# The band mask of a windowed attention's second pass: products on TensorE replaced by a GpSimd selection

## The chip, the cores and the metric

One Trainium2 chip, one of its cores. The metric is the device time of one execution in microseconds. Names of engines: PE is TensorE (PEld its weight loads), DVE is VectorE, ACT is ScalarE, POOL is GpSimd, SP is the engine that issues most DMAs.

## The reference

Four layers follow one another on x of 8 x 256 tokens by 256: a windowed attention, a routed layer with 16 experts, a linear attention, and a top-2 layer with 8 experts. The change lies in the first, which has 16 heads of depth 16 and no projections. Keys and values are both the context.

```
q = heads(layernorm(x)); k = v = heads(ctx)
scores = einsum('bhcid,bhcjd->bhcij', q_c, k_c)        # chunks of 128 queries, keys of 3 chunks
band = abs(j - w - i) <= w                             # w = 128
scores = where(band & (key in range), scores, big_neg)
out = einsum('bhcij,bhcjd->bhcid', softmax(scores), v_c)
x = x + tanh(g_xattn[0]) * out
```

A sequence has 256 tokens, two chunks. So a query meets both key blocks of 128: its own wholly, the other cut along a diagonal.

## The kernel before

The first attention works in 16 units, one for each batch entry and each half of the heads (8 heads). Each engine runs the function `step(n)` for n from -2 to 18 by its own hand-written order, and the engines are tied by counting semaphores. Step n holds three ages of unit: unit n+2 is prepared, unit n goes through the first pass, unit m = n-2 through the second. Steps 3 to 14 are a loop of four steps, run three times; a step is the same in it and outside it, but for some loads and projections in the first steps.

Preparation of u = n+2: PE transposes the normalised queries and the context (`split_transposes`), ACT, DVE (the residue, `res`) and POOL cut the numbers into bf16 terms (`parts`), SP writes them to scratch memory (L187) and loads them back as `q6` and `k6` (L198), in a layout of six terms of 16 rows.

First pass, unit n: for each of its 8 heads (`pass1`, two heads for each of the four turns u of PE's step) two products give scores of 128 queries by 256 keys (L488), and after each a product of `ident` with `low` or `upp` adds -1e30 to the block that the band cuts (L490). DVE reduces each head to the maximum of each query (`heads`, L423). Scores have two buffers, so head h waits until head h-2 is reduced. POOL cuts the maxima into three bf16 terms (`mp`, L268 to L274), PE transposes them (`max_transposes`), ACT copies them (`mts`, L359), and SP copies them into three more rows of `q6` (L177).

Second pass, unit m: the product has keys on the partitions, and the maxima are subtracted by the three rows (`pass2`, L506). Here too each of the four products of a turn is followed by a mask product (L508). ACT takes the exponential of two heads at once (`exps`, L327, 128 x 1024), and writes it to SBUF (`pexp`). The value products (`values`, L518, f32, four heads at a time in 32 columns each) also give the sum of the weights, by a column of ones in `v32`. There are two groups of 16 products for each unit, `values(m, 0)` and `values(m, 1)`. ACT copies each result (`evac`), PE transposes it (`out_transposes`, L526), DVE divides by the sum and adds to x (`norm`).

In PE's step the turns u = 0 to 3 each hold two heads of `pass1`, then `pass2(m, u)`. After them come: at u=0 `values(m-1, 1)` and then `split_transposes(n+2)`; at u=1 `out_transposes(m-1, 1)`; at u=2 `values(m, 0)`, and `max_transposes(n-1)` ahead of the turn; at u=3 `out_transposes(m, 0)`. DVE's step is: `norm(m-1, 0)`, heads 0 to 2, residue, head 3, `norm(m-1, 1)`, heads 4 to 7. ACT's: exponential 0, `evac(m-1, 1)`, `parts`, `mts`, exponentials 1 and 2, `evac(m, 0)`, exponential 3, two normalisations of queries. POOL's: `mp`, `parts`, copy to `cu`, copy to `v32`.

After its steps POOL sets constants and takes the reciprocal roots for the next layer norm (`next_pool`, four groups); DVE's part of it (`next_dve`) is spread over steps 15 to 18 already. A barrier of all engines ends the attention.

Of the kernel before, what the change touches and what calls it, by code (L numbers as in the profile page):

```python
# [8 lines left out]
ALU = mybir.AluOpType  # L9
AX = mybir.AxisListType  # L10

P = 128
# [4 lines left out]
NU = 2 * B  # L17
TERMS = 6
KR = TERMS * DH
KM = KR + 3  # L20
# [75 lines left out]
def attention(nc, top, a, K):  # L96

    x_sb, ctx_sb, gates, identf = K["x"], K["ctx"], K["gates"], K["identf"]
    next_dve, next_pool, _, _ = K["ln_b"]
    x, ctx_in, g_x, g_f = a["x"], a["ctx_1024"], a["g_xattn"], a["g_ffn"]  # L100
    with ExitStack() as ctx:
        sb = lambda n, s, d: ctx.enter_context(nc.sbuf_tensor("a_" + n, s, d))
        ps = lambda n, s, d: ctx.enter_context(nc.psum_tensor(n, s, d))
        sem = top
# [37 lines left out]
        s_s1, s_mx, s_mp, s_mt, s_mte = sem("s_s1"), sem("s_mx"), sem("s_mp"), sem("s_mt"), sem("s_mte")  # L142
        s_s2, s_e, s_pv, s_oe, s_ot, s_n = (sem(n) for n in ("s_s2", "s_e", "s_pv", "s_oe", "s_ot", "s_n"))
        s_xw, s_zr, s_nm = sem("s_xw"), sem("s_zr"), sem("s_nm")
# [62 lines left out]
        def _(e):  # L207
# [42 lines left out]
            copy_ctx(Unit(0))  # L250

            def step(n):
                if n.reg is None and n.c == -1:
                    e.wait_ge(s_cx[1], 16)
# [7 lines left out]
                if m.valid():  # L262

                    r = m.mod(2)
                    src = nm[:, r].rearrange("p h c -> p c h")
                    wait(e, s_mx, m.times(HU, HU))
                    wait(e, s_mt, (m - 2).times(1, 1))
                    e.tensor_copy(mp[:, r, :, 0, :], src).then_inc(s_mp, 1)  # L268
                    wait(e, s_mp, m.times(4, 1))
                    e.tensor_tensor(mres[:], src, mp[:, r, :, 0, :], ALU.subtract).then_inc(s_mp, 1)  # L270
                    wait(e, s_mp, m.times(4, 2))
                    e.tensor_copy(mp[:, r, :, 1, :], mres[:]).then_inc(s_mp, 1)
                    wait(e, s_mp, m.times(4, 3))
                    e.tensor_tensor(mp[:, r, :, 2, :], mres[:], mp[:, r, :, 1, :], ALU.subtract).then_inc(s_mp, 1)  # L274
                u = n + 2
                if u.prepared():
# [5 lines left out]
                    e.tensor_tensor(pr[:, 4, :], res[:, 0:S], pr[:, 2, :], ALU.subtract).then_inc(s_p3, 1)  # L282
                    e.tensor_tensor(pr[:, 1, :], res[:, S:2 * S], pr[:, 3, :], ALU.subtract).then_inc(s_p3, 1)
                if (n + 2).prepared() and not first:
                    copy_ctx(n + 3)
                if n.valid():
                    r = n.mod(4)
# [4 lines left out]
                if n.reg is None and n.c in STATISTICS_AT:  # L292
                    rsqrt(STATISTICS_AT[n.c])
            over_units(e, step, -2, NU)

            e.memset(K["zeros"][:], 0.0).then_inc(s_zr, 1)
            e.memset(K["onesb"][:], 1.0).then_inc(s_zr, 1)
            e.memset(K["tri"][:], 1.0).then_inc(s_zr, 1)
            e.memset(K["onesf"][:], 1.0).then_inc(s_zr, 1)
            e.wait_ge(s_zr, 4)  # L300

            e.affine_select(out=K["tri"][:], in_=K["tri"][:], compare_op=ALU.is_gt, fill=0.0, base=0,
                            pattern=[[1, P]], channel_multiplier=-1).then_inc(s_zr, 1)
            e.wait_ge(s_zr, 5)
            next_pool(e)

        @block.scalar
        def _(e):
# [21 lines left out]
            def step(n):  # L330
# [6 lines left out]
                if m.valid():  # L337
                    exps(m, 0)
                if (m - 1).valid():
                    evac(m - 1, 1)  # L340
                if u.prepared():
                    wait(e, s_tt, u.times(1, 1))
                    if u.reg is not None or u.c >= 2:
# [3 lines left out]
                    e.activation(parts[:, u.mod(2), 0:6:5, :], M[:].rearrange("p (s t) -> p s t", s=2),  # L347
                                 ACT.Copy).then_inc(s_p1, 1)
                if n.reg is None and n.c == 0:
                    normalise(n + 3)  # L350
# [108 lines left out]
        def _(e):  # L459
# [34 lines left out]
            def pass2(m, u):  # L494
# [7 lines left out]
                for a in range(2):  # L502
                    h = 2 * u + a
                    for c in range(2):
                        o = 1 - c
                        e.matmul(S2[u % 2][:, a, c, :], k6[0:KM, r, h, P * c:P * c + P], q6[0:KM, r, h, :],  # L506
                                 start=True, stop=True)
                        i = e.matmul(S2[u % 2][:, a, c, P * o:P * o + P], ident[:], (low if c == 0 else upp)[:],  # L508
                                     start=False, stop=True, skip_group_check=True)
                i.then_inc(s_s2, 1)  # L510

            def values(m, g):
                wait(e, s_e, m.times(4, 2 * g + 2))
                wait(e, s_v, m.times(1, 1))
# [14 lines left out]
            def step(n):  # L529
# [4 lines left out]
                for u in range(4):  # L534
                    if u == 2 and (n - 1).valid():
                        max_transposes(n - 1)
                    if n.valid():
                        pass1(n, 2 * u)
                        pass1(n, 2 * u + 1)
                    if m.valid():  # L540
                        pass2(m, u)
                    if u == 0 and (m - 1).valid():
                        values(m - 1, 1)
                    if u == 0 and (n + 2).prepared():
                        split_transposes(n + 2)
                    if project is not None and n.c < 0 and u == 0:
# [7 lines left out]
                    if u == 1 and (m - 1).valid():  # L554
                        out_transposes(m - 1, 1)
                    if u == 2 and m.valid():
                        values(m, 0)
                    if u == 3 and m.valid():
# [1693 lines left out]
```

## Time and profile before

| | |
|---|---|
| median of 3 timed runs | 822.12 us (814.87 to 823.66) |
| the profiled execution | 808.97 us, span of its instructions 807.3 us |
| mean granted clock of TensorE | 0.967 of full speed |
| busy in the span | PE 717.8, PEld 595.8, DVE 378.3, ACT 318.0, POOL 337.4 us |

The profile is of one execution. "Busy" sums what an engine's instructions cover. Ends of matmuls are modelled and overlap the next one, so the start of the next instruction tells more than a duration. In a timeline a row is a run of like instructions: start, length, engine, line, operation, output and input, count, and in brackets the idle time ahead of it with what the profile takes for its cause.

### The profile page before, as it was taken

The page shows a single profiled execution, that of the slowest core. Times are in us where ns is not written, and L with a number is a line of the kernel's source. Part 1 is how long each engine was busy: PE and PEld are TensorE (multiplying, and loading weights), DVE is VectorE, ACT ScalarE, POOL GpSimd, SP SyncE. Part 2 cuts the span into 40 slices and gives each one's busy share as a digit, 9 for nine tenths or more (in the row PEclk, how much of TensorE's full clock was granted, in tenths as well). Part 3 has the DMA queues.
Part 4 walks back from the last instruction along what each step waited for, and adds up shares of the span by engine and source line. Part 5 has one row for each costly group of instructions (what it writes and reads, how often), then busy time and mean ns, then how long its engine had stood idle before and what let it go on. Part 6 is the DMA issues. An engine that isn't in the chain of part 4 may idle for free. (4 is left out here: it accounts for less than half of the span.)

```text
span 807.3 us, 16614 instructions
## 1 busy us (share of the span) xinstructions
PE 717.8 (89%) x5329; PEld 595.8 (74%) x5329; DVE 378.3 (47%) x1097; ACT 318.0 (39%) x854; POOL 337.4 (42%) x453
## 2 busy tenths in 40 slices
PE   5778999998788999995788985799999999999994
PEld 2446676665366999995666653599999999999994
DVE  3468777776555744534878857121212222121220
ACT  4325666666514333330556530232233322332231
POOL 5133333332216655342356421644455444554332
PEclk9989999999999999998999867999999999999998
DMA  4965665665397799823344436356563443354311
GB/s 143 218 135 124 130 119 120 120 125 129 125 363 244 268 372 354 293 74 117 41 72 60 117 131 205 86 143 182 138 162 59 100 102 61 68 144 130 68 23 14
DMA packets 146834, 114.61 MB, mean 142 GB/s; under 512 B 50465, under 2 KB 138188, under 8 KB 146762
## 3 DMA queue, kind: packets, MB, share of 16 engines
q1 hardware_dynamic: 136490, 100.59, 45.4%
q0 software_dynamic: 10272, 13.13, 7.8%
q8 instruction: 37, 0.61, 0.3%
q14 instruction: 35, 0.29, 0.1%
HBM read 153.02 MB, written 24.40 MB: 220 GB/s over the span
## 5 line engine op out<-in xcount | busy, mean ns | idle before, releaser
L1010 ACT ACTIVATE e_hT<-e_HP,e_col 128x128 f32<-128x128 f32 x312 | 88.9, 368 | 185.7 <-PE e_HP L976 185.7
L976 PEld LDWEIGHTS e_HP<-e_rT,w_up 128*128 128x128 f32 x1248 | 145.3, 192 | 4.0 <-DVE e_rT L1022 2.1
L976 PE MATMUL e_HP<-e_rT,w_up 128*128 128x128 f32 x1248 | 145.8, 275 | 1.6 <-DVE e_rT L1022 1.6
L988 PE MATMUL e_Y<-w_down,e_hT 128*128 128x256 f32 x624 | 141.0, 379 | 0.0
L988 PEld LDWEIGHTS e_Y<-w_down,e_hT 128*128 128x128 f32 x624 | 115.6, 190 | 14.2
L1065 POOL DMA_INDIRECT out<-e_yo,d_table x39 | 63.1, 1618 | 126.4 <-DVE e_yo L1035 115.2
L423 DVE TENSOR_REDUCE a_nm<-S 128x2 f32<-128x512 f32 x128 | 83.5, 684 | 40.9 <-PE S L490 40.0
L1022 DVE TENSOR_SCALAR e_rT<-e_T,e_col 128x128 f32<-128x128 f32 x78 | 28.4, 406 | 118.4 <-PE e_T L965 118.4
L327 ACT ACTIVATE a_pexp<-S 128x1024 f32<-128x1024 f32 x64 | 64.7, 1016 | 31.8 <-PE S L508 31.2
L1032 DVE TENSOR_TENSOR e_yo<-e_Y,e_b2b 128x256 f32<-128x256 f32 x39 | 16.6, 425 | 109.5 <-PE e_Y L988 109.5
L488 PE MATMUL S<-a_k,a_q 96*128 96x256 bf16 x256 | 51.9, 279 | 11.6 <-DMA a_k<-scr 7.6
L796 PEld LDWEIGHTS e_HP<-e_rT,w_up 128*128 128x128 f32 x512 | 59.5, 192 | 2.2 <-DVE e_rT L849 1.5
L796 PE MATMUL e_HP<-e_rT,w_up 128*128 128x128 f32 x512 | 60.0, 275 | 1.0 <-DVE e_rT L849 1.0
L837 ACT ACTIVATE e_hT<-e_HP,e_col 128x128 f32<-128x128 f32 x128 | 36.3, 368 | 58.6 <-PE e_HP L796 58.6
L808 PE MATMUL e_Y<-w_down,e_hT 128*128 128x256 f32 x256 | 57.7, 379 | 0.0
L506 PE MATMUL S<-a_q,a_k 99*128 99x256 bf16 x256 | 51.3, 277 | 2.9 <-DMA a_q<-a_mts 2.1
L808 PEld LDWEIGHTS e_Y<-w_down,e_hT 128*128 128x128 f32 x256 | 47.5, 190 | 5.8
L1053 POOL DMA_INDIRECT e_rows<-rows,d_table x39 | 40.4, 1036 | 22.9 <-issue 22.9
L488 PEld LDWEIGHTS S<-a_k,a_q 96*128 96x128 bf16 x256 | 25.3, 99 | 26.9 <-DVE a_nm L423 16.4
L1058 POOL DMA_INDIRECT e_gate<-gate,d_table x39 | 39.3, 1007 | 11.9 <-issue 11.9
L881 POOL DMA_INDIRECT y<-e_yo,b_table x16 | 16.7, 1045 | 55.3 <-DVE e_yo L856 54.8
L280 POOL CAST a_parts<-a_res 128x512 bf16<-128x512 f32 x17 | 10.4, 610 | 67.7 <-DVE a_res L435 67.7
(337 smaller groups left out, 1224.3 us busy)
## 6 DMA issues: line engine op xcount, KB each, us to landing
w_up<-L_ffn_w_in SPq DMA_DIRECT2D x39, 1024.0 KB
w_down<-L_ffn_w_in SPq DMA_DIRECT2D x39, 1024.0 KB
w_up<-L_ffn_W_in SPq DMA_DIRECT2D x16, 1024.0 KB, 9.4
w_down<-L_ffn_W_in SPq DMA_DIRECT2D x16, 1024.0 KB, 9.9
e_b2b<-L_ffn_b_in SPq DMA_DIRECT2D x55, 128.0 KB, 3.4
scr<-a_parts SPq DMA_DIRECT2D x51, 128.0 KB
a_q<-scr SPq DMA_DIRECT2D x17, 192.0 KB, 3.8
a_k<-scr SPq DMA_DIRECT2D x17, 192.0 KB, 4.3
```

The source lines that it names most:

```text
L327: e.activation(pexp[:, u].rearrange("p a b t -> p (a b t)"), S2[u % 2][:].rearrange("p a b t -> p (a b t)"), ACT.Exp).then_inc(s_e, 1)
L423: e.tensor_reduce(nm[:, n.mod(2), h, :], S1[h % 2][:], axis=AX.X, op=ALU.max, negate=True).then_inc(s_mx, 1)
L488: e.matmul(dst[:, c, :], q6[0:KR, r, h, P * c:P * c + P], k6[0:KR, r, h, :], start=True, stop=True)
L506: e.matmul(S2[u % 2][:, a, c, :], k6[0:KM, r, h, P * c:P * c + P], q6[0:KM, r, h, :], start=True, stop=True)
L796: i = e.matmul(HP[r][:, j, :], w1[:, n % WR, k, P * j:P * j + P], rT[:, r, k, :], start=(k == 0), stop=(k == 1))
L808: i = e.matmul(Y[r][:, 0:D], hT[:, r, j, :], w2[:, n % WR, j, :], start=(j == 0), stop=(j == NJ - 1))
L976: i = e.matmul(HP[r][:, j, :], w1[:, n % WR, k, P * j:P * j + P], rT[:, r, k, :], start=(k == 0), stop=(k == 1))
L988: i = e.matmul(Y[r][:, 0:D], hT[:, r, j, :], w2[:, n % WR, j, :], start=(j == 0), stop=(j == NJ - 1))
L1010: i = e.activation(hT[:, r, j, :], HP[r][:, j, :], ACT.Gelu, bias=col[:, n % 4, j:j + 1])
L1053: e.indirect_dma_start(rows[:, r], None, K["rows"], by(n, 0), bounds_check=TOK - 1, oob_is_err=False).then_inc(s_rw[r], 16)
L1058: e.indirect_dma_start(gate[:, n % 4], None, K["gate2"], by(n, 1), bounds_check=2 * TOK - 1, oob_is_err=False).then_inc(s_g[n % 4], 16)
L1065: e.indirect_dma_start(outs, by(n, 2), yo[:, n % YR], None, bounds_check=TOK - 1, oob_is_err=False, compute_op=ALU.add).then_inc(s_os[n % ...
```

## The change

The second pass's products no longer get a mask product. After each exponential POOL sets the cut-off half blocks to zero in `pexp`, in place: two selections, one for each key block, each over two heads by 128 queries. A new semaphore, `s_bm`, counts them, and the value products wait for it in place of the exponentials' own. The selections are spread over POOL's step. `values(m, 0)` moves on PE from u=2 to u=3, between `pass1` and `pass2`; `split_transposes` moves ahead of `values(m-1, 1)`. ACT's `parts` moves ahead of `evac(m-1, 1)`. POOL's steps run to 18, and the constants and three of the four `next_pool` groups move into steps 16 to 18.

```
         @block.gpsimd
...
+            def band(m, u):
+                wait(e, s_e, m.times(4, u + 1))
+                for c in range(2):
+                    off = pexp[:, u, :, c, P * (1 - c):P * (2 - c)]
+                    i = e.affine_select(out=off, in_=off, compare_op=ALU.is_ge, fill=0.0, base=0,
+                                        pattern=[[0, 2], [2 * c - 1, P]], channel_multiplier=1 - 2 * c)
+                i.then_inc(s_bm, 1)
+
             def step(n):
+                m2 = n - 2
...
                     e.tensor_tensor(mp[:, r, :, 2, :], mres[:], mp[:, r, :, 1, :], ALU.subtract).then_inc(s_mp, 1)
+                if (m2 - 1).valid():
+                    band(m2 - 1, 3)
+                if m2.valid():
+                    band(m2, 0)
                 u = n + 2
                 if u.prepared():
...
                     e.tensor_tensor(pr[:, 1, :], res[:, S:2 * S], pr[:, 3, :], ALU.subtract).then_inc(s_p3, 1)
+                if m2.valid():
+                    band(m2, 1)
                 if (n + 2).prepared() and not first:
                     copy_ctx(n + 3)
+                if m2.valid():
+                    band(m2, 2)
...
-            over_units(e, step, -2, NU)
...
+                if n.reg is None and n.c == NU:
+                    constants()
+                if n.reg is None and n.c >= NU:
+                    next_pool(e, n.c - NU, n.c - NU)
...
+            over_units(e, step)
+            next_pool(e, 3, 3)
...
         @block.scalar
...
-                if (m - 1).valid():
-                    evac(m - 1, 1)
                 if u.prepared():
...
                     e.activation(parts[:, u.mod(2), 0:6:5, :], M[:].rearrange("p (s t) -> p s t", s=2),
                                  ACT.Copy).then_inc(s_p1, 1)
+                if (m - 1).valid():
+                    evac(m - 1, 1)
...
         @block.tensor
...
                     for c in range(2):
-                        o = 1 - c
-                        e.matmul(S2[u % 2][:, a, c, :], k6[0:KM, r, h, P * c:P * c + P], q6[0:KM, r, h, :],
-                                 start=True, stop=True)
-                        i = e.matmul(S2[u % 2][:, a, c, P * o:P * o + P], ident[:], (low if c == 0 else upp)[:],
-                                     start=False, stop=True, skip_group_check=True)
+                        i = e.matmul(S2[u % 2][:, a, c, :], k6[0:KM, r, h, P * c:P * c + P], q6[0:KM, r, h, :],
+                                     start=True, stop=True)
                 i.then_inc(s_s2, 1)
 
             def values(m, g):
-                wait(e, s_e, m.times(4, 2 * g + 2))
+                wait(e, s_bm, m.times(4, 2 * g + 2))
...
+                    if u == 3 and m.valid():
+                        values(m, 0)
                     if m.valid():
                         pass2(m, u)
+                    if u == 0 and (n + 2).prepared():
+                        split_transposes(n + 2)
                     if u == 0 and (m - 1).valid():
                         values(m - 1, 1)
-                    if u == 0 and (n + 2).prepared():
-                        split_transposes(n + 2)
...
-                    if u == 2 and m.valid():
-                        values(m, 0)
```

## Rows read from the trace of the kernel before

**Rows 1.** Busy us of the engines by stretch, steady steps, with clock and DMA.

```profile
core 0: us, PE busy (x) PEld busy (x) DVE busy (x) ACT busy (x) POOL busy (x), PEclk, DMA share, GB/s
...
100.00:120.00 20.00, 19.11 (x229) 13.63 (x222) 15.59 (x32) 13.64 (x21) 7.87 (x21) 1.00 0.62 120
```

**Rows 2.** Timeline of SP: copies of the maxima in steps 4, 5 and 15.

```profile
80.13 0.80 SPq L177 DMA_DIRECT2D a_q<-a_mts  x1
...
89.58 0.79 SPq L177 DMA_DIRECT2D a_q<-a_mts  x1
...
187.59 8.25 SPq L177 DMA_DIRECT2D a_q<-a_mts  x2
```

**Rows 3.** Timeline of PE and PEld from one first value product to the next.

```profile
99.73 1.07 PE L518 MATMUL O<-a_pexp,a_v 128*32 128x256 f32 x16
...
100.73 0.10 PEld L488 LDWEIGHTS S<-a_k,a_q 96*128 96x128 bf16 x1 [0.41 <-DVE a_nm L423]
...
102.79 0.10 PEld L488 LDWEIGHTS S<-a_k,a_q 96*128 96x128 bf16 x1 [0.54 <-DVE a_nm L423]
102.80 0.28 PE L488 MATMUL S<-a_k,a_q 96*128 96x256 bf16 x1 [0.31 <-DMA a_k<-scr]
...
109.45 1.07 PE L518 MATMUL O<-a_pexp,a_v 128*32 128x256 f32 x16
```

**Rows 4.** The same, second pass of u=0, second value product, transposes of the maxima.

```profile
103.43 0.10 PEld L506 LDWEIGHTS S<-a_q,a_k 99*128 99x128 bf16 x1
...
103.60 0.22 PE L508 MATMUL S<-a_low,a_ident 128*128 128x128 bf16 x1
...
103.66 0.27 PE L506 MATMUL S<-a_q,a_k 99*128 99x256 bf16 x1
...
104.26 0.59 PEld L518 LDWEIGHTS O<-a_pexp,a_v 128*32 128x32 f32 x16 [0.16 <-issue]
...
107.70 0.12 PEld L477 LDWEIGHTS M<-a_ident,a_mp 128*24 128x24 bf16 x2 [0.43 <-issue]
```

**Rows 5.** Timeline of POOL at the start: selections on 128 elements.

```profile
4.71 0.28 POOL L227 TENSOR_SCALAR_AFFINE_SELECT a_ident<-a_ident 128x128 bf16<-128x128 bf16 x1
...
5.20 0.28 POOL L231 TENSOR_SCALAR_AFFINE_SELECT a_upp<-a_upp 128x128 bf16<-128x128 bf16 x1
```

**Rows 6.** Timeline of POOL in a steady step; last, the groups' row of one small operation.

```profile
107.75 0.61 POOL L280 CAST a_parts<-a_res 128x512 bf16<-128x512 f32 x1 [3.34 <-DVE a_res L435]
108.54 0.67 POOL L282 TENSOR_TENSOR a_parts<-a_res,a_parts 128x256 bf16<-128x256 f32 x1 [0.18 <-POOL a_parts L280]
...
109.84 0.39 POOL L239 COPY a_cu<-ctx_sb 128x256 f32 x1
110.18 0.39 POOL L289 COPY a_v<-ctx_sb 128x256 f32 x1
...
L268 POOL CAST a_mp<-a_nm 128x16 bf16<-128x16 f32 x16 | 3.1, 196 | 31.5 <-DVE a_nm L423 30.6 <-DMA ctx_sb<-ctx_in 0.9
```

**Rows 7.** Timeline of DVE in a steady step.

```profile
101.28 1.29 DVE L423 TENSOR_REDUCE a_nm<-S 128x2 f32<-128x512 f32 x2 [0.39 <-PE S L490]
...
106.29 0.69 DVE L423 TENSOR_REDUCE a_nm<-S 128x2 f32<-128x512 f32 x1 [1.51 <-PE S L490]
106.90 0.68 DVE L435 TENSOR_TENSOR a_res<-M,a_parts 128x512 f32<-128x512 f32 x1
...
109.28 1.27 DVE L423 TENSOR_REDUCE a_nm<-S 128x2 f32<-128x512 f32 x2
```

**Rows 8.** Timeline of ACT: the exponential behind the second pass of u=0.

```profile
104.46 1.02 ACT L327 ACTIVATE a_pexp<-S 128x1024 f32<-128x1024 f32 x1 [0.38 <-PE S L508]
```

**Rows 9.** Timeline of PE in the last steps: transposes, and second value products.

```profile
189.32 0.39 PE L526 MATMUL O<-identf,a_ot 128*128 128x128 f32 x2
...
192.36 1.07 PE L518 MATMUL O<-a_pexp,a_v 128*32 128x256 f32 x16 [0.43 <-DVE a_on L408]
...
198.98 1.07 PE L518 MATMUL O<-a_pexp,a_v 128*32 128x256 f32 x16 [0.21 <-ACT a_pexp L327]
...
204.92 1.07 PE L518 MATMUL O<-a_pexp,a_v 128*32 128x256 f32 x16 [0.89 <-ACT a_pexp L327]
```

More of the change, by code:

```diff
@@ L142, in attention @@
         s_s1, s_mx, s_mp, s_mt, s_mte = sem("s_s1"), sem("s_mx"), sem("s_mp"), sem("s_mt"), sem("s_mte")
-        s_s2, s_e, s_pv, s_oe, s_ot, s_n = (sem(n) for n in ("s_s2", "s_e", "s_pv", "s_oe", "s_ot", "s_n"))
+        s_s2, s_e, s_pv, s_oe, s_ot, s_n, s_bm = (sem(n) for n in ("s_s2", "s_e", "s_pv", "s_oe", "s_ot", "s_n", "s_bm"))
         s_xw, s_zr, s_nm = sem("s_xw"), sem("s_zr"), sem("s_nm")
@@ L293, in step, with constants @@
                     rsqrt(STATISTICS_AT[n.c])
-            over_units(e, step, -2, NU)
[L296 to L305, printed above, removed]
+                if n.reg is None and n.c == NU:
+                    constants()
+                if n.reg is None and n.c >= NU:
+                    next_pool(e, n.c - NU, n.c - NU)
+            def constants():
+                e.memset(K["zeros"][:], 0.0).then_inc(s_zr, 1)
+                e.memset(K["onesb"][:], 1.0).then_inc(s_zr, 1)
+                e.memset(K["tri"][:], 1.0).then_inc(s_zr, 1)
+                e.memset(K["onesf"][:], 1.0).then_inc(s_zr, 1)
+                e.wait_ge(s_zr, 4)
+                e.affine_select(out=K["tri"][:], in_=K["tri"][:], compare_op=ALU.is_gt, fill=0.0, base=0,
+                                pattern=[[1, P]], channel_multiplier=-1).then_inc(s_zr, 1)
+                e.wait_ge(s_zr, 5)
+            over_units(e, step)
+            next_pool(e, 3, 3)
         @block.scalar
```

## The prediction

> **What bounds the kernel now.** I began with the busy time by stretches of 20 us, because the change touches the first attention only (its last value product starts at 204.92 of 807 us [rows 9]). There PE is busy 19.1 of 20 us, DVE 15.6, ACT 13.6 and POOL 7.9, at full granted clock [rows 1]. This invites "PE is the bound, and POOL has room". But PE's ends are modelled and overlap, so its share must not be read so. I took the length of a step from a row that comes once per step, SP's copy of the maxima: 80.13 in step 4, 187.59 in step 15, 107.46 us for 11 steps, **9.77 us** a step [rows 2]. Then I followed one step on PE. From one value product (99.73) to the same one a step later (109.45) are 9.72 us, and in them PE stands still for 0.54 us at 102.79 [rows 3]. The releaser named there is DVE's maximum, but the next row shows the matmul itself waiting for the DMA that fills k6 [rows 3]. Without that wait PE's own ring would take 9.72 - 0.54 = 9.18 us. So the preparation of later units, through SP and scratch memory, sets the pace by about half a microsecond. SP's shortest step is 9.45 us (80.13 to 89.58) [rows 2]; I take it as the floor of SP's ring, however PE is spared, since SP's program stays as it is.
>
> **What is removed.** 256 mask products of the second pass, 16 a step. In PE's order a mask product takes 0.06 us (103.60 to 103.66) [rows 4]: 16 x 0.06 = 0.96 us a step, 15 us in all. By the above at most 9.77 - 9.45 = 0.32 us a step of it can be had.
>
> **What is added.** 128 selections on POOL of 2 x 128 f32 in each partition, two after each exponential. The trace has the operation on 128 elements only: three of them start 0.49 us apart, first to last, 0.245 each (4.71, 5.20) [rows 5]. Below lies a plain copy of 256 f32, 0.34 us from start to start (109.84 to 110.18) [rows 6]; above, twice the 128-element form, 0.49. A gain below the copy is excluded, because a selection reads and writes as much as it. I take the middle, 0.41, so **0.82 a pair** (0.68 to 0.98).
> The GPSIMD Engine Reference of the Trainium skill (Performance pitfalls for Q7 kernels) gives 2.03 cycles an element for a compare-and-select body that is not unrolled, and 1.2 GHz: an estimate of 0.43 us for 256 elements. By it the sum at the end would be 0.7 us larger.
>
> In a step n, with m = n-2, POOL's order is now: four small operations on the maxima, the selection of unit m-1's last exponential, that of m's first, the three operations that write `parts`, m's second, the copy to `cu`, m's third, the copy to `v32`. Each selection waits for an exponential; behind it are queued `parts` (hence SP's scratch writes) and the maxima. POOL's work per step becomes 1.5 (four times 0.20 and a semaphore of 0.18) + 2.09 (107.75 to 109.84) + 0.74 + 4 x 0.82 = 7.6 us [rows 6], below the period. What counts is where PE waits for it.
>
> **What is moved, and the ring that it closes.** `values(m, 0)` stood after pass 2 of u=2, ahead of pass 1 of u=3; now it stands after that pass 1. Before, its 1.00 us on PE ran while DVE reduced heads 4 and 5, for which heads 6 and 7 of pass 1 wait (two score buffers). Now PE waits for DVE first and does the value product afterwards. And `values(m-1, 1)` waits for a selection which waits for the last exponential of the step before. Together these close a ring, one step long:
> - `values(m-1, 1)` to the next product on PE, head 2 (the transposes that stood between have moved ahead of it): 1.00 (99.73 to 100.73) [rows 3].
> - pass 1 of a head to DVE's maximum: 0.55 (100.73 to 101.28) [rows 3, 7].
> - DVE: head 2, residue, head 3, normalisation, up to head 4: 106.29 to 109.28, 2.99; heads 4 and 5: 1.27; together 4.26 [rows 7].
> - DVE to PE 0.12 (residue ends 106.90 + 0.68 = 107.58, transposes of the maxima start 107.70); pass 1 of head 7, 0.32 (half of 102.79 to 103.43); PE's change to value products 0.15 (four pairs of 0.17 after 103.43 end at 104.11, and they start at 104.26): 0.59 [rows 3, 4, 7].
> - `values(m, 0)`: 1.00.
> - pass 2 of u=3 to its exponential: 1.03 (103.43 to 104.46) less four mask products: 0.79 [rows 4, 8].
> - the exponential: 1.02 [rows 8].
> - to POOL 0.17 (107.58 to 107.75), the pair 0.82, its end 0.04 (0.28 long against 0.245 between starts), POOL's semaphore 0.18: 1.21 [rows 5, 6].
>
> Sum 1.00 + 0.55 + 4.26 + 0.59 + 1.00 + 0.79 + 1.02 + 1.21 = **10.42 us** (10.28 to 10.58 with the pair's ends), longer than 9.77: +0.65 a step, over the 12 steps from 3 to 15 **+7.8** (6.1 to 9.7). The other rings stay below. POOL, from `values(m-1, 1)`: 1.00 + 0.55 to head 2, 1.46 to `parts` (106.29 to 107.75), 2.09, three pairs 2.46, copies 0.74, maxima 1.5, end and semaphore 0.22: 10.0 [rows 3, 6, 7]. SP 9.45: it gains slack, and the wait for k6 goes. The transposes of unit n+2 and ACT's `parts` come about 1.2 us earlier, but DVE's residue still stands behind head 2, which lies behind `values(m-1, 1)`. I cost this move at nothing; if the residue did not cover it, the gain would go to SP, which is not on the ring.
>
> **The tail.** In steps 16 to 18, without pass 1, the exponentials pace PE, and each selection lies bare between an exponential and its value product. From one `values(m-1, 1)` to the next took 6.62 us (192.36 to 198.98) and 5.94 (to 204.92) [rows 9]. By the terms above it becomes: value product and pass 2 to exponential 1.79, exponential 1.02, selection 1.21, value product 1.00, pass 2 0.79, exponential 1.02, selection 1.21, in all 8.04; and 0.8 more in the first, where the transposes of the last maxima come between. That is +2.2 and +2.1. Ahead of them, 3.04 us lay between the last transposes of step 15 and the value product (189.32 to 192.36); by the ring it is 1.00 + 0.79 + 1.02 + 1.21 less the 1.44 of value product and pass 2, 2.58: -0.46. Tail **+3.9** (five pairs: 3.2 to 4.7). The powers and constants that POOL does in these steps lie in its gaps between the exponentials, at nothing. All later work starts behind the barrier that ends the attention, so a shift carries to the end one for one.
>
> **Sum:** 7.8 + 3.9 = **+11.7 us** (9.3 to 14.4). The profiled execution took 809.0 us (span 807.3 and 1.7 around it): 820.7 against its own time. The median of the three timed runs, 822.1, is 13 us above it, and they span 9 us; about one per cent (8 us) can be told from no change here. Against the median: **833.8 us**.
>
> **Rivals.**
> 1. *Not slower: SP's ring paces and the waits for POOL lie in its shadow.* If the ring of 10.42 does not close, because the selections or DVE's heads come earlier than I time them, the step falls to SP's 9.45: 12 x -0.32 = -3.8, and with the tail 822.2. It decides where my ring is over by 0.97 us, more than the pair's whole uncertainty; against it stands that each link is a wait in the program. For it: SP is the bound now, and POOL is idle 60% of a step. Chance 0.22.
> 2. *Faster:* as 1, and the tail shows only the two units' mask products that it loses (2 x 0.96 = 1.9 us): 822.1 - 3.8 - 1.9 = 816.4. Chance 0.10.
> 3. *POOL becomes the bound.* The strided, in-place selection is not in the trace; at 0.6 us each, near the 0.67 of a two-input operation on 256 elements [rows 6], POOL's ring is 10.0 + 3 x 0.38 = 11.2: +17 in the steps, 3.9 + 5 x 0.38 in the tail: 845. Chance 0.10.
>
> **How the numbers follow.** The forecast has 0.58; its own bounds give 831 to 837. The range leaves out rivals 2 and 3, 2 in 10: **818 to 842**. Slower by over 1% (above 830.3): most of the forecast, and rival 3, 0.55. Within 1%: rival 1, and the forecast where its terms are oversized, 0.35. Faster by over 1%: 0.10.
>
> **What the profile after would show.** Right: 10.4 us between SP's copies of the maxima; no wait of pass 1 for the DMA of k6; PE waiting for POOL's selection ahead of `values(m-1, 1)`, 0.5 to 0.7 us a step; PE waiting for DVE's maxima ahead of heads 6 and 7, about 1.2 us a step; selections 0.41 us apart; 8 us between the last `values(m-1, 1)`. Wrong: steps near 9.4 with PE still waiting for DMA (rivals 1 and 2), or POOL without gaps from `parts` to the maxima (rival 3). What would upset it most is a selection outside 0.34 to 0.49 us, or DVE's stretch from head 2 to head 5 no longer in one piece.

## The result and the profile after

The changed kernel takes 832.74 us (median of 10 runs, 827.85 to 838.25), the kernel before 817.75 us (10 runs, 812.28 to 828.35). The ratio is **1.018, with an interval of 1.014 to 1.023**: slower by 15 us, where the prediction had 11.7. Its 833.8 us lies 1 us off because two misses cancel: the median that it started from was 4.4 us above that of the ten runs, and the effect was 3.3 us too small.

The profiled execution after took 834.9 us, the one before 809.0. The difference of 25.9 us can be laid out along the span by ACT's copy of the maxima in steps 3 and 15 and by the first instruction behind the barrier (`b_xn`). To step 3: -0.3. Twelve steps, 116.18 before and 127.67 after: +11.5. From there to `b_xn`, 26.52 and 31.54: +5.0. Behind the barrier, where nothing was changed: 595.2 and 604.9, +9.7. The last term is not the change's. A second profile of the kernel before (e8 below) has 606.6 there. The stages that the change touches make up 11.5 + 5.0 - 0.3 = 16.2 us, near the 15.0 between the medians.

A steady step after, on PE and PEld, from one second value product to the next (start, duration, engine, line; in brackets the idle time ahead and who ended it):

```profile
118.34 0.41 PE L492 MATMUL M<-identf,a_qn 128*128 128x128 f32 x2 [0.63 <-ACT a_qn L337]
118.90 0.59 PEld L537 LDWEIGHTS O<-a_pexp,a_v 128*32 128x32 f32 x16 [0.17 <-issue]
...
119.90 0.10 PEld L510 LDWEIGHTS S<-a_k,a_q 96*128 96x128 bf16 x1 [0.41 <-issue]
...
124.18 0.10 PEld L510 LDWEIGHTS S<-a_k,a_q 96*128 96x128 bf16 x1 [1.08 <-DVE a_nm L445]
...
125.22 0.59 PEld L537 LDWEIGHTS O<-a_pexp,a_v 128*32 128x32 f32 x16 [0.16 <-issue]
...
126.22 0.33 PEld L527 LDWEIGHTS S<-a_q,a_k 99*128 99x128 bf16 x4 [0.41 <-issue]
...
129.54 0.59 PEld L537 LDWEIGHTS O<-a_pexp,a_v 128*32 128x32 f32 x16 [0.17 <-issue]
```

This answers to [rows 3, 4]. The step is 129.54 - 118.90 = 10.64 us, against 9.72 there. The DMA that fills k6 no longer ends a wait. PE stands 1.08 us ahead of head 6 for DVE's maxima, as forecast. But ahead of the value product there is no wait for POOL: PE waits one instruction earlier, in the transposes (L492), and for **ACT**.

ACT and then POOL in the same step:

```profile
116.23 1.02 ACT L349 ACTIVATE a_pexp<-S 128x1024 f32<-128x1024 f32 x1
117.15 0.86 ACT L337 ACTIVATE a_qn<-x_sb,nmr,rstd 128x128 f32 x2
117.92 1.01 ACT L349 ACTIVATE a_pexp<-S 128x1024 f32<-128x1024 f32 x1
...
126.87 1.02 ACT L349 ACTIVATE a_pexp<-S 128x1024 f32<-128x1024 f32 x1
```

```profile
113.36 0.76 POOL L256 TENSOR_SCALAR_AFFINE_SELECT a_pexp<-a_pexp 128x256 f32<-128x256 f32 x2
114.08 0.39 POOL L239 COPY a_cu<-ctx_sb 128x256 f32 x1
...
117.42 0.86 POOL L256 TENSOR_SCALAR_AFFINE_SELECT a_pexp<-a_pexp 128x256 f32<-128x256 f32 x2 [0.42 <-ACT a_pexp L349]
```

The exponential of the last score tile ends at 117.25. POOL selects it until 118.28, and ACT normalises the activations of unit n+3 (L337, two instructions) until 118.01. Both follow the same exponential. The transposes of those activations now stand ahead of the value product, so the value product starts 0.62 us after the selection is done. Two selections and the start of what follows are 0.72 us apart (113.36 to 114.08), so **0.36** from start to start, at the low end of the prediction's 0.34 to 0.49; with its end a pair is 0.76 long, and 0.85 to 0.88 where it meets an addition on DVE.

DVE in the same step, which answers to [rows 7]: head 2, the residue, and from 123.45 heads 4 to 7; head 5 ends at 123.45 + 1.27 = 124.72.

```profile
117.36 0.29 DVE L438 TENSOR_TENSOR x_sb<-x_sb,a_on 128x128 f32 x1
...
120.45 0.69 DVE L445 TENSOR_REDUCE a_nm<-S 128x2 f32<-128x512 f32 x1 [1.60 <-PE S L512]
121.06 0.68 DVE L457 TENSOR_TENSOR a_res<-M,a_parts 128x512 f32<-128x512 f32 x1
...
123.45 2.57 DVE L445 TENSOR_REDUCE a_nm<-S 128x2 f32<-128x512 f32 x4
```

The groups of the page show the same for the whole kernel (busy us and mean ns of one; idle time ahead and who ended it). POOL's selections, which answer to [rows 5, 6], wait for the exponentials; 50.2 us for 128 are 0.39 each.

```profile
L256 POOL TENSOR_SCALAR_AFFINE_SELECT a_pexp<-a_pexp 128x256 f32<-128x256 f32 x128 | 50.2, 414 | 29.8 <-ACT a_pexp L349 29.3
```

PE's waits of the stretch 70:197 of the kernel after (total us, times, longest) leave one wait for a selection in 12 steps:

```profile
PE M L492 <- ACT a_qn L337: 6.3, 11, 0.6
...
PE O L537 <- POOL a_pexp L256: 0.5, 1, 0.5
```

In the last steps the value products of the kernel after, which answer to [rows 9], do wait for POOL, one by one:

```profile
202.98 1.07 PE L537 MATMUL O<-a_pexp,a_v 128*32 128x256 f32 x16 [1.11 <-POOL a_pexp L256]
...
207.40 1.94 PE L537 MATMUL O<-a_pexp,a_v 128*32 128x256 f32 x16 [1.66 <-POOL a_pexp L256]
...
212.37 1.07 PE L537 MATMUL O<-a_pexp,a_v 128*32 128x256 f32 x16 [1.13 <-POOL a_pexp L256]
...
219.66 1.07 PE L537 MATMUL O<-a_pexp,a_v 128*32 128x256 f32 x16 [1.64 <-POOL a_pexp L256]
```

Between the second value products (202.98, 212.37, 219.66) lie 9.39 and 7.29 us, before 6.62 and 5.94. The one of 1.94 us instead of 1.07 ran at half the clock. So did the first product behind the attention, 3.75 us long where the profile of before has 1.95 for the same work:

```profile
222.87 3.75 PE L1422 MATMUL S<-c_wkv,w_down 128*128 128x512 f32 x4 [0.52 <-issue]
```

In SP's rows, which answer to [rows 2], the copies of the maxima are 10.19 us apart from step 4 to 5; from 80.63 to 197.78 they are 117.15 / 11 = 10.65.

```profile
80.63 0.80 SPq L177 DMA_DIRECT2D a_q<-a_mts  x1
...
90.82 0.79 SPq L177 DMA_DIRECT2D a_q<-a_mts  x1
...
197.78 8.62 SPq L177 DMA_DIRECT2D a_q<-a_mts  x2
```

**The clock must be read beside the times.** Busy us by stretch, after (the first row answers to [rows 1]); third from the end, PE's granted clock in shares of 2.4 GHz:

```profile
core 0: us, PE busy (x) PEld busy (x) DVE busy (x) ACT busy (x) POOL busy (x), PEclk, DMA share, GB/s
...
100.00:120.00 20.00, 16.20 (x169) 9.91 (x168) 14.03 (x29) 12.21 (x19) 13.06 (x34) 1.00 0.56 110
...
140.00:160.00 20.00, 16.66 (x164) 9.91 (x162) 13.05 (x26) 9.97 (x17) 11.46 (x29) 0.91 0.56 107
...
220.00:240.00 20.00, 16.05 (x68) 8.54 (x61) 7.87 (x24) 9.40 (x20) 5.22 (x10) 0.66 0.40 119
```

One step of after, in 140:160, takes 12.24 us at a clock of 0.91; the ten others between the copies of steps 3 and 14 take 10.54 to 10.73, and the last 9.44. Executions fall into a faster and a slower state: the ratios, clocks and excesses below go by the faster one, the medians by all executions. In 51 executions of the kernel before (its profile and those beside the experiments) the time falls by 5.9 us for each 0.01 of mean granted clock, with a scatter of 1.5 us: 815.2 us at 0.9544 is their mean. The 12 executions of after average 833.2 us at 0.9439. At that clock the line of before gives 815.2 + 1.05 x 5.9 = 821.4, so after is **11.8 us above it**; the other 6.2 us go with the lower clock. Below, each kernel's "excess" is worked out so.

The excess leaves out what a lower clock costs, and part of that cost lies in the attention itself. The step of 12.24 us is some 1.6 longer than its neighbours, the value product at half the clock 0.87, the first product behind the attention 1.80: 4.3 of the 16.2 us, and 11.9 without them. In the steps, stretches at a lower clock are seen only with all the selections. From 80 to 180 us, in stretches of 20, after and e9 (below) each have one at 0.91 and e3 four at 0.85 to 0.91; the eleven other profiles have 1.00 throughout. How the selections would bring this about, no run shows.

### The profile page after: what moved, and what is told of

Read it like the earlier page. It is cut to its first block and busy times, and to the rows that moved or that the text cites. A ratio compares the mean times of both kernels' runs of the same rounds, so it can differ in the third digit from the quotient of the medians.

```text
span 833.2 us, 16299 instructions
## 1 busy us (share of the span) xinstructions
PE 727.8 (87%) x5073; PEld 590.0 (71%) x5073; DVE 378.5 (45%) x1097; ACT 316.3 (38%) x854; POOL 386.1 (46%) x581
## 5 line engine op out<-in xcount | busy, mean ns | idle before, releaser
L510 PE MATMUL S<-a_k,a_q 96*128 96x256 bf16 x256 | 54.4, 283 | 16.1 <-DVE a_nm L445 11.8
L256 POOL TENSOR_SCALAR_AFFINE_SELECT a_pexp<-a_pexp 128x256 f32<-128x256 f32 x128 | 50.2, 414 | 29.8 <-ACT a_pexp L349 29.3
L1077 POOL DMA_INDIRECT e_gate<-gate,d_table x39 | 39.3, 1008 | 11.9 <-issue 11.9
L537 PE MATMUL O<-a_pexp,a_v 128*32 128x256 f32 x512 | 36.0, 401 | 7.5 <-POOL a_pexp L256 7.4
```

Of the source, the lines that this page charges most:

```text
L256: i = e.affine_select(out=off, in_=off, compare_op=ALU.is_ge, fill=0.0, base=0, pattern=[[0, 2], [2 * c - 1, P]], channel_multiplier=1 - 2 ...
L510: e.matmul(dst[:, c, :], q6[0:KR, r, h, P * c:P * c + P], k6[0:KR, r, h, :], start=True, stop=True)
L1077: e.indirect_dma_start(gate[:, n % 4], None, K["gate2"], by(n, 1), bounds_check=2 * TOK - 1, oob_is_err=False).then_inc(s_g[n % 4], 16)
```

## The experiments

Two theories. **A**, the prediction's: the selection is a link of a ring from step to step. **B**: the order of PE is what costs, through the transposes and the normalisation on ACT; the selection lies beside them. "Step" below is the median of the 12 steps between ACT's copies of the maxima in steps 3 and 15; "mean step" in the text is the mean of the same 12 (9.68 before). "Tail" is from step 15's copy to `b_xn`. The kernel before had medians of 816.55 to 818.08 beside the experiments. Ratio and excess of e1 rest on two executions (mean 821.9 us, against a mean of 815.7 in 12 of before beside it), those of e3 on three.

| kernel | us (runs) | ratio, interval | step us | tail us | excess us | clock |
|---|---|---|---|---|---|---|
| before | 817.75 (10) | 1 | 9.77 | 26.5 | 0 | 0.954 |
| after | 832.74 (10) | 1.018, 1.014 to 1.023 | 10.56 | 31.5 | +11.8 | 0.944 |
| e1_no_select | 828.89 (4) | 1.008, no interval | 10.56 | 25.1 | +7.1 | 0.955 |
| e2_order_only | 829.26 (4) | 1.018, 1.011 to 1.024 | 10.82 | 25.5 | +12.7 | 0.952 |
| e3_select_only | 857.81 (4) | 1.047, 1.038 to 1.056 | 12.78 | 31.7 | +30.7 | 0.938 |
| e4_no_mask | 820.54 (10) | 1.006, 1.002 to 1.009 | 9.85 | 26.9 | -1.2 | 0.944 |
| e5_value_late | 818.14 (10) | 1.001, 0.996 to 1.006 | 10.17 | 25.5 | +4.5 | 0.957 |
| e6_split_early | 822.34 (10) | 1.007, 1.002 to 1.011 | 9.89 | 27.7 | +3.5 | 0.946 |
| e7_copy_by_act | 818.69 (10) | 1.002, 0.998 to 1.007 | 9.51 | 28.0 | +0.4 | 0.950 |
| e8_before_again | 825.81 (1) | 1 | 9.78 | 26.5 | | 0.941 |
| e9_norm_early | 829.01 (6) | 1.021, 1.015 to 1.026 | 10.08 | 30.6 | +8.0 | 0.941 |
| e10_split_norm_early | 817.48 (12) | 1.003, 0.999 to 1.008 | 9.55 | 26.5 | +0.4 | 0.952 |
| e11_and_copy_by_act | 822.46 (11) | 1.009, 1.004 to 1.013 | 9.51 | 27.7 | +2.4 | 0.947 |
| e12_half_select | 823.44 (6) | 1.013, 1.007 to 1.018 | 9.43 | 31.1 | +1.8 | 0.944 |

**e1: after without the selections.** Nothing masks the second pass.

```
-                if (m2 - 1).valid():
-                    band(m2 - 1, 3)
-                if m2.valid():
-                    band(m2, 0)
...
             def values(m, g):
-                wait(e, s_bm, m.times(4, 2 * g + 2))
+                wait(e, s_e, m.times(4, 2 * g + 2))
```

> The changed kernel without POOL's 128 selections; the value products wait for the exponentials themselves. The second pass is left unmasked, so the cut-off keys count. Theory A (as recorded: the selection of the last exponential holds the second value product): the ring of 10.42 us loses 1.21 and gains 0.08, 9.3, so SP's 9.45 paces; the steps lose 12 x 1.15 us and the tail about 4: some 18 us below the changed kernel, 3 below the kernel before. Theory B (as the trace after reads: that product stands behind the moved transposes of unit n+2, which wait for ACT's normalisation behind the last exponential, 1.65 us in place of 1.21; and the first value product stands behind DVE's heads): steps stay at 10.6 us, only the tail shrinks by 4 to 5: about 10 us above the kernel before.

The step stays at 10.56 us, to the hundredth that of after, though POOL does nothing between exponential and value product. The tail falls from 31.5 to 25.1. PE in e1 shows the same wait in the transposes and none at the value product:

```profile
118.99 0.41 PE L484 MATMUL M<-identf,a_qn 128*128 128x128 f32 x2 [0.64 <-ACT a_qn L329]
119.55 1.07 PE L529 MATMUL O<-a_pexp,a_v 128*32 128x256 f32 x16
```

So theory A falls for the steps, and holds for the tail.

**e2: before with the diff's order of PE and ACT, mask products kept, no selection.**

```
                     if n.valid():
                         pass1(n, 2 * u)
                         pass1(n, 2 * u + 1)
+                    if u == 3 and m.valid():
+                        values(m, 0)
                     if m.valid():
                         pass2(m, u)
+                    if u == 0 and (n + 2).prepared():
+                        split_transposes(n + 2)
                     if u == 0 and (m - 1).valid():
                         values(m - 1, 1)
-                    if u == 0 and (n + 2).prepared():
-                        split_transposes(n + 2)
...
-                    if u == 2 and m.valid():
-                        values(m, 0)
...
```

> The kernel before with the change's order on PE and ACT alone: mask products kept, no selections, the value products wait for the exponentials. Theory A: ring 10.42 - 1.21 + 0.08 + 0.24 (mask products of the turn u=3) = 9.5, so steps as before or 0.2 shorter: within 0.5% of the kernel before. Theory B: 10.64 + 0.24 = 10.9 us a step, +13 us over 12 steps, tail as before: about 1.6% slower than before, with PE waiting for DVE's maxima ahead of heads 6 and 7 for over 1 us a step.

The order alone takes the step from 9.77 to 10.82 and the kernel to the same ratio as the whole change. SP's copies in e2, from step 3 to 15, are (200.71 - 70.84) / 12 = 10.82 apart; PE waits for the same normalisation:

```profile
70.84 0.82 SPq L177 DMA_DIRECT2D a_q<-a_mts  x1
...
200.71 7.75 SPq L177 DMA_DIRECT2D a_q<-a_mts  x2
```

```profile
120.77 0.41 PE L470 MATMUL M<-identf,a_qn 128*128 128x128 f32 x2 [0.60 <-ACT a_qn L315]
```

With e1 and e2 the steps of the change are laid out: order +1.05 (9.77 to 10.82), mask products -0.26 (to 10.56), and in this order the selections 0.00. The 0.26 fits four mask products of 0.06, which stand in the ring of e2 between the value product and the exponential.

**e3: the selections with the old order** (the reverse of the order part, taken from after).

```
...
-                    if u == 3 and m.valid():
-                        values(m, 0)
                     if m.valid():
                         pass2(m, u)
+                    if u == 0 and (m - 1).valid():
+                        values(m - 1, 1)
                     if u == 0 and (n + 2).prepared():
                         split_transposes(n + 2)
-                    if u == 0 and (m - 1).valid():
-                        values(m - 1, 1)
...
+                    if u == 2 and m.valid():
+                        values(m, 0)
```

> The changed kernel with PE and ACT in the old order: selections in place of mask products, POOL's order as in the change. Both theories: the first value product, back at u=2, waits for the second selection, which stands behind parts on POOL. From the residue's end: 0.17 + 2.09 + 0.93 to it, 1.00, pass 1 0.65, 0.65 to the exponential, 1.02, selection 1.1, 1.00, transposes 0.4, 0.56, 0.61, 0.68: 10.8 to 10.9 us a step, so +13 us in the steps and +4 in the tail, about 2% slower than before. Rival: if POOL's selections arrive in time, 9.45 us a step and +4 in the tail: as before.

A miss: 12.78 us a step, where 10.8 to 10.9 had been expected. About half of it is the clock. The step from 137.77 to 149.60, nearly all of it in a stretch at full clock, takes 11.83 us; four of the twelve steps take 11.7 to 11.8, seven 12.8 to 13.7, and the last 10.1. So some 0.9 us is left for the order. Busy us of e3, columns as above:

```profile
120.00:140.00 20.00, 15.23 (x134) 10.06 (x126) 11.13 (x23) 9.46 (x15) 8.84 (x22) 0.85 0.49 86
140.00:160.00 20.00, 14.46 (x162) 9.89 (x163) 11.21 (x24) 10.39 (x18) 10.66 (x30) 1.00 0.51 103
```

PEld of e3 waits for POOL ahead of both value products:

```profile
127.24 0.59 PEld L537 LDWEIGHTS O<-a_pexp,a_v 128*32 128x32 f32 x16 [1.72 <-POOL a_pexp L256]
...
132.64 0.37 PEld L537 LDWEIGHTS O<-a_pexp,a_v 128*32 128x32 f32 x12 [1.83 <-POOL a_pexp L256]
```

POOL of e3 shows why. In its order the small operations on the maxima stand ahead of the selections; they wait for DVE's heads, and PE computes the scores for these behind the value product that waits for a selection:

```profile
130.35 0.20 POOL L277 CAST a_mp<-a_nm 128x16 bf16<-128x16 f32 x1 [1.75 <-DVE a_nm L445]
...
131.82 1.49 POOL L256 TENSOR_SCALAR_AFFINE_SELECT a_pexp<-a_pexp 128x256 f32<-128x256 f32 x4
```

With all the selections in this order of POOL, then, the old places of the value products cost more than the late ones: the late order is a price of the change as it stands. e12 below keeps the first value product early with half of the selections.

**e4: before without the second pass's mask products.**

```
-                        i = e.matmul(S2[u % 2][:, a, c, P * o:P * o + P], ident[:], (low if c == 0 else upp)[:],
-                                     start=False, stop=True, skip_group_check=True)
```

> The kernel before without the second pass's mask products and with nothing in their place; the second pass is left unmasked. What the removal is worth by itself. If SP's ring paces (both theories): 9.45 us a step at best, 12 x -0.32 = -3.8 and -1.9 in the tail: 0.5 to 0.7% faster. Rival (PE is the bound): 16 x 0.96 = 15 us, 1.9% faster.

The expected gain is not there: the mean step is 9.61 against 9.68 in the first profile of before, 0.07 us. PE's work in the second pass lies beside the chain that paces before. The time is even 0.6% longer, at a clock of 0.944 against 0.954; at its own clock the kernel is 1.2 us below before's line.

**e5 and e6: one move each, in the kernel before.** e5 has only `values(m, 0)` moved; e6 has only `split_transposes` ahead of `values(m - 1, 1)`, and ACT's `parts` ahead of `evac(m - 1, 1)`.

```
+                    if u == 3 and m.valid():
+                        values(m, 0)
...
-                    if u == 2 and m.valid():
-                        values(m, 0)
```

```
...
+                    if u == 0 and (n + 2).prepared():
+                        split_transposes(n + 2)
                     if u == 0 and (m - 1).valid():
                         values(m - 1, 1)
-                    if u == 0 and (n + 2).prepared():
-                        split_transposes(n + 2)
```

> The kernel before with one move alone: the first value product goes behind pass 1 of u=3. Theory B (rings of waits set the step): second value product 1.00, transposes 0.39, to head 2 0.56, DVE 4.26, to the first value product 0.50, that 1.00, pass 2 0.68, transposes 0.21, pass 1 0.65, pass 2 of u=0 0.68, gap 0.15: 10.1 us a step, +4 us in all, 0.4 to 0.5% slower. Rival (the whole loss of the order sits in this move): 10.8 us a step, +13 us.

> The kernel before with the other move alone: the transposes of unit n+2 ahead of the second value product, and ACT's parts ahead of its copy. Theory B: from the first value product 1.00, pass 1 0.65, pass 2 0.89, exponential 1.02, normalisations 0.78 and 0.13, transposes 0.44, gap 0.15, then 1.00, 0.56, 0.61, 0.68, 0.12, 0.41, 0.28, 1.00, 0.08: 9.8 us a step, as before within 0.3%. Rival (the wait for ACT's normalisations alone is the loss): 10.8 us a step, +13 us.

By the mean steps (9.68 before) the first adds 0.47 us (10.15), the second 0.20 (9.88), both together 1.06 (e2, 10.74). They don't add up; that each alone leaves slack which the other uses up would explain it, but was not followed in the traces. In total time e5 can't be told from before; its mean clock was the highest of the table, and its excess is 4.5 us.

**e7: before, with the DMA that copies the maxima issued by ACT behind `exps(m, 1)`.**

```
-                m = n - 1
-                if m.valid():
-                    wait(e, s_mte, m.times(1, 1))
-                    e.dma_start(q6[KR:KM, m.mod(4), :, :],
...
+                if (n - 1).valid():
+                    w = n - 1
+                    wait(e, s_mte, w.times(1, 1))
+                    e.dma_start(q6[KR:KM, w.mod(4), :, :],
...
```

> The kernel before with the copy of the maxima issued by ACT, behind the exponential of u=1, in place of SP. If SP's ring is what paces the kernel before (9.45 us at least, of which 1.05 is this copy), PE's own ring of 9.2 us remains: -0.5 us a step, -6 to -7 us, 0.7 to 0.9% faster. Rival: the copy now lands after PE wants it at u=0, or PE paces already: no change or up to 0.5 us a step slower.

A miss: the mean step went from 9.68 to 9.61 only. SP, one issue of some 0.8 us poorer, waits about a microsecond a step for POOL's `parts` instead (SP's waits in e7 from 100 to 180: total us, times, longest; before, the second row is 0.5 us in 2 times):

```profile
SPq L73 <- DMA scr<-a_parts: 18.9, 8, 2.6
SPq L73 <- POOL a_parts L278: 7.7, 8, 1.4
```

So SP's occupancy is not what paces before. That the preparation's chain through SP does is traced under e12.

**e8: before, profiled again.**

> The kernel before, unchanged, for a second trace of it. Its steps should again be 9.8 us and its attention end near 212 us, whatever the execution as a whole takes; if the 595 us behind the attention in the first trace were luck of the granted clock, they are some 600 to 604 here at a lower clock.

The steps agree with the first profile (9.78 against 9.77), and so does the tail (26.52 both). What differs is the clock, 0.941 in the mean against 0.967. Behind the barrier e8 has 0.67 in 220:240, where the first profile has 1.00:

```profile
220.00:240.00 20.00, 19.34 (x101) 17.06 (x99) 6.86 (x12) 5.43 (x12) 1.09 (x2) 0.67 0.94 322
```

The first profile of before was an execution at an unusually high clock, and the 25.9 us between the two first profiles overstate the change.

**e9: after, with ACT's normalisation ahead of the last exponentials.** From step 3 on it stands behind `evac(m - 1, 1)`, not at the end of the step.

```
+                early = n.reg is not None or n.c > 2
+                if u.prepared() and early:
+                    normalise(n + 3)
...
-                if u.prepared() and not first and not (n.reg is None and n.c == 0):
+                if u.prepared() and not first and not (n.reg is None and n.c == 0) and not early:
```

> The changed kernel with ACT's normalisations for unit n+3 moved from the end of its step into the gap behind its copy of the value products, from step 3 on. Theory B: the moved transposes no longer wait behind the last exponential, so the second value product meets its selection: 0.17 + 0.72 + 0.22 = 1.1 to 1.25 us behind the exponential in place of 1.65: 10.1 to 10.25 us a step in place of 10.6, -5 to -6 us against the changed kernel, about 1.2% above the kernel before. Rival: the transposes are not what holds it, steps stay at 10.6.

Right: 10.08 us (mean step 10.17), 0.48 less than after. And now the wait that the prediction had named appears, first in PEld's rows of e9, then in POOL's:

```profile
119.23 0.25 PEld L495 LDWEIGHTS M<-identf,a_qn 128*128 128x128 f32 x2
...
120.13 0.59 PEld L540 LDWEIGHTS O<-a_pexp,a_v 128*32 128x32 f32 x16 [0.43 <-POOL a_pexp L256]
```

```profile
119.21 0.86 POOL L256 TENSOR_SCALAR_AFFINE_SELECT a_pexp<-a_pexp 128x256 f32<-128x256 f32 x2 [0.42 <-ACT a_pexp L349]
```

The excess falls from 11.8 to 8.0 us. In the ratio (1.021, after 1.018) it is not seen; e9's mean clock was lower still, 0.941.

**e10: e6 and the early normalisation together, in the kernel before; e11: e10 with e7's copy.** Their edits are those shown.

> The kernel before, mask products kept, no selections, with the transposes of unit n+2 ahead of the second value product and the same normalisations moved early. Theory B: the preparation of a unit, a chain over two steps, starts 1.15 us sooner and no longer waits for ACT: PE's ring of 9.2 and SP's of 9.4 us remain, -0.35 us a step, -4 us, 0.5% faster than before. Rival: the preparation is not what paces, no change.

> As the one before, and the copy of the maxima issued by ACT behind the exponential of u=1, so SP's ring falls to 8.4 us. PE's ring of 9.2 us remains: -0.55 us a step, -6 to -7 us, 0.8% faster than before. Rival: no change, if the steps alternate as with that copy alone.

Both miss: mean steps of 9.65 and 9.55, where 9.3 and 9.2 had been expected. The earlier transposes start nothing sooner, because DVE's residue stands behind head 2 in DVE's order, and head 2 behind the value product in PE's.

**e12: half of the selections.** After with selections for the score tiles u=0 and 2, mask products for u=1 and 3, `values(m, 0)` at its old place, the normalisation early and the copy by ACT.

```
+                        if u % 2:
+                            o = 1 - c
+                            i = e.matmul(S2[u % 2][:, a, c, P * o:P * o + P], ident[:], (low if c == 0 else upp)[:],
+                                         start=False, stop=True, skip_group_check=True)
...
-                wait(e, s_bm, m.times(4, 2 * g + 2))
+                wait(e, s_e, m.times(4, 2 * g + 2))
+                wait(e, s_bm, m.times(2, g + 1))
```

> As the one before, but the turns u=0 and u=2 of the second pass get POOL's selection and lose their mask products, the turns u=1 and u=3 keep the products; the value products stay where the kernel before has them. The two selections lie in POOL's gaps, far ahead of their value products; PE's ring loses the 0.24 us of u=0: 8.95 us, steps of 9.0 to 9.2, -8 us in the steps and -1 in the tail: 1.0 to 1.1% faster than before. Rival: PE is not what paces once the rest is out of the way, and a thinner PE lowers the granted clock: no better than the one before.

The step is the shortest of all (9.43), though longer than the 9.0 to 9.2 expected, and the kernel is slower by 1.3%: its tail is 4.5 us longer than before's. Its trace shows the chain that paces such steps, over **two** steps: the residue on DVE (117.80), the parts on POOL, the write to scratch and the loads by SP, pass 1 on PE, the next residue but one (136.80): 19.00 us, 9.5 a step. In before the same two residues are 19.71 apart. Rows of e12, engine after engine:

```profile
117.80 0.68 DVE L456 TENSOR_TENSOR a_res<-M,a_parts 128x512 f32<-128x512 f32 x1
...
136.80 0.68 DVE L456 TENSOR_TENSOR a_res<-M,a_parts 128x512 f32<-128x512 f32 x1
```

```profile
118.66 0.61 POOL L286 CAST a_parts<-a_res 128x512 bf16<-128x512 f32 x1 [1.38 <-DVE a_res L456]
```

```profile
121.03 1.88 SPq L182 DMA_DIRECT2D scr<-a_parts  x3
...
125.48 0.59 SPq L193 DMA_DIRECT2D a_q<-scr  x1
...
128.73 0.60 SPq L193 DMA_DIRECT2D a_k<-scr  x1
```

In its tail PE of e12 waits for DVE's `a_on`, 2.45 us ahead of one value product that then runs at half the clock:

```profile
200.16 1.93 PE L541 MATMUL O<-a_pexp,a_v 128*32 128x256 f32 x16 [2.45 <-DVE a_on L429]
```

DVE is late because the change put the reciprocal roots (`rstd`, of `next_pool`) into POOL's steps 16 to 18: in e12 they stand behind a selection and the constants, and DVE, in order, waits for them before it divides.

```profile
198.08 1.01 POOL L690 TENSOR_TENSOR rstd<-vare,mhalf 128x4 f32<-128x4 f32 x1
```

```profile
199.12 0.39 DVE L674 SCALAR_TENSOR_TENSOR nmr<-mv,rstd 128x4 f32<-128x4 f32 x1 [2.51 <-POOL rstd L690]
```

In after DVE waits 2.51 us for the same roots (until 210.42), but there the value product behind it (212.37) still waits for its selection.

The first product behind its attention takes 3.22 us, again at a lower clock. Of the four profiles with selections, three have it long (after and e9 3.75, e12 3.22; e3 1.95), of the ten without none (1.95 or 1.96). No run separates the selections from the thinner stream of work on PE. No version beat the kernel before.

## Why the prediction came out as it did

- **That it is slower, by a ring through the late `values(m, 0)`: right.** DVE's unbroken stretch from head 2 to head 5 (4.26 us forecast, and 120.45 to 124.72 measured), the 1.00 of each value product, and the waits ahead of heads 6 and 7 (1.08 and 0.32 us) came as written (1.40 together, 1.2 forecast); the wait for k6's DMA went.
- **The failed step: "I cost this move at nothing"** (the transposes of unit n+2). The argument was that DVE's residue covers an earlier start. It looked at what the move releases, and not at what the moved instruction itself waits for. On PE, in order, the transposes now hold up the value product until ACT has normalised, and ACT does that behind the last exponential: exponential end 127.89 to value product 129.54, **1.65 us**, in place of the 1.21 for the selection. With the measured terms the ring is 1.00 + 0.56 + 4.26 + 0.50 + 1.00 + 0.65 + 1.02 + 1.65 = 10.64, the step as measured. e1 (no selection, same step) and e9 (early normalisation, 0.48 less) show this link. That the step came near the 10.42 forecast is thus in part luck: as the kernel stands, the selection costs its steps nothing.
- **With it fell a forecast row:** PE does not wait 0.5 to 0.7 us a step for POOL. In e9, where ACT is out of the way, it waits 0.43, and the link is 119.04 to 120.13 = 1.09. The ring of the prediction with that and the measured terms is 10.08, which is e9's step. The ring was there; a longer one, through ACT, ran beside it.
- **Two oversized terms:** 0.59 to the value product was 0.50, and 0.79 to the exponential 0.65. They hid 0.23 of the 0.44 us missed, so the step of 10.42 forecast was 10.64 in the ring.
- **The selection's price:** 0.36 us, inside the bounds and below the 0.41 taken. By the GPSIMD Engine Reference of the Trainium skill (Performance pitfalls for Q7 kernels) the estimate was 0.43; the trace, with 0.36, does not agree, and the measurement decides.
- **The tail:** +3.9 forecast. To the last value product it is 19.33 before and 22.85 after, +3.5, by the mechanism as written (a selection bare between exponential and value product; without selections, e1, the tail is 25.1). Of that, 0.87 is the value product at half the clock (1.94 for 1.07), so the term was oversized. From there to `b_xn` came another 1.5 (7.19 to 8.69), which no term had: the first product there takes 1.80 longer (3.75 for 1.95) at the lower clock.
- **The steps' price:** 7.8 forecast, 11.5 in the profile, of which about 1.6 is the one step at the clock of 0.91. The rest is the link above, and a base of 9.77 where the mean step was 9.68, less a last step of 9.44. Without the stretches at half the clock the steps cost 9.9 us and the tail 2.3, where 7.8 and 3.9 had been forecast: that their sum of 12.2 is near 11.7 is luck.
- **"SP's ring sets the pace", with a floor of 9.45 for the step:** half right. The preparation does pace the kernel before, and steps of 9.43 to 9.55 are the least that any kernel showed. But it does so as a chain over two steps through DVE, POOL, SP and PE, not by SP's occupancy (e7), and without mask products the step gained 0.07 us, not 0.32 (e4).
- **The clock:** no term had it. 6.2 of the 18.0 us between the mean times go with a mean clock lower by 0.010; in the profiled execution 4.3 us of such cost lie in the attention and in the product behind it.

## What to carry to other kernels

When an instruction is moved earlier on an engine that works in order, ask first what it waits for itself, and whether that is done by then; it now holds up all that it was moved past. A cost found for the operation that was added (here the selection) is shown only when the kernel without that operation is faster in that stage. Compare two profiles by stages with the granted clock beside each, and profile the unchanged kernel twice before a difference in untouched code is explained.

## What the runs showed of the hardware that was not expected

- A selection in place on 2 x 128 f32 in each partition takes 0.36 us from start to start on GpSimd, about as long as a plain copy of as many elements (0.34, [rows 6]).
- A pair of selections beside DVE's addition of two tiles in SBUF (L438) took 0.85 to 0.88 us, alone 0.76 to 0.78. The Trainium skill's page SBUF — State Buffer (Who interferes with whom) says that a VectorE instruction with two inputs in SBUF contends with a GpSimd instruction that reads SBUF, as the two share a read port. The trace agrees: in after the addition starts at 117.36, the selection at 117.42.
- The granted clock fell to its lower level (1.2 GHz) in the first product behind the attention in three of the four kernels with selections (3.22 and 3.75 us long), and in none of ten profiles without (1.95 or 1.96). Later it falls without selections too: 220:240 has 0.67 in e8 and 0.79 in e1.
- The mean granted clock is not the same for all kernels: 0.954 in 51 executions of before, 0.944 in 12 of after, 0.944 without mask products (e4), but also 0.946 with them (e6). What sets it in these kernels is not settled.
